# Two groups of small self-attention weight products trade places around the cross-attention scores

## The diff under test

On TensorE, the two query-key centring products (`wqkt`) go ahead of the scores, where the value and bias products (`wvt`, `fbias`) were, and those go behind the scores, where `wqkt` was. The product `wvo` moves from behind the scores to behind the last transposition of probabilities. On ScalarE, the copy of `wqkt` goes ahead of the three copies that wait for the bias product. Buffers, shapes and the number of instructions stay as they were.

```diff
@@ block.scalar
             nc.scalar.activation(q_raw[:, :], p_q[:, 0:T], ACT.Copy).then_inc(q_raw_ready, 1)
+            act.wait_ge(wqkt_ps, 1)
+            nc.scalar.activation(wqkt[:, :, :], p_wqkt.rearrange("p (i d) -> p i d", i=2), ACT.Copy,
+                                 scale=F_ROOT).then_inc(wqkt_ready, 1)
             act.wait_ge(bias_ps, 1)
             nc.scalar.activation(xbias[:, :], p_bias[:, 0:D], ACT.Copy).then_inc(xbias_ready, 1)
             nc.scalar.activation(wvt[:, :], p_wvt, ACT.Copy).then_inc(wvt_ready, 1)
...
-            act.wait_ge(wqkt_ps, 1)
-            nc.scalar.activation(wqkt[:, :, :], p_wqkt.rearrange("p (i d) -> p i d", i=2), ACT.Copy,
-                                 scale=F_ROOT).then_inc(wqkt_ready, 1)
             act.wait_ge(wvo_ps, 1)
             nc.scalar.activation(wvo[:, :], p_wvo, ACT.Copy).then_inc(wvo_ready, 1)
@@ block.tensor
-            nc.tensor.matmul(p_wvt, fwv, cm[:, :], start=True, stop=True)
-            nc.tensor.matmul(p_fbias, fwo, col("f_bv"), start=True, stop=True).then_inc(bias_ps, 1)
+            for i, w in enumerate((fwq, fwk)):
+                last = nc.tensor.matmul(p_wqkt[:, i * D:(i + 1) * D], w, cm[:, :], start=True, stop=True)
+            last.then_inc(wqkt_ps, 1)
             pe.wait_ge(q_raw_ready, 1)
             keep_warm("q", p_q)
...
                 last.then_inc(scores, 1)
-            for i, w in enumerate((fwq, fwk)):
-                last = nc.tensor.matmul(p_wqkt[:, i * D:(i + 1) * D], w, cm[:, :], start=True, stop=True)
-            last.then_inc(wqkt_ps, 1)
-            pe.wait_ge(fbias_ready, 1)
-            nc.tensor.matmul(p_wvo, wvt[:, :], fwo, start=True, stop=True).then_inc(wvo_ps, 1)
+            nc.tensor.matmul(p_wvt, fwv, cm[:, :], start=True, stop=True)
+            nc.tensor.matmul(p_fbias, fwo, col("f_bv"), start=True, stop=True).then_inc(bias_ps, 1)
...
             turn_probs(3)
+            pe.wait_ge(fbias_ready, 1)
+            nc.tensor.matmul(p_wvo, wvt[:, :], fwo, start=True, stop=True).then_inc(wvo_ps, 1)
             weigh_values(1)
```

## The program it belongs to

```python
x = x + mamba(layernorm(x), ...)                    # selective scan, 16 states
x = x + cross_attention(layernorm(x), ctx, ...)     # 16 heads of 8, masked in blocks of 32
# the last block:
q = h @ Wq + bq; k = h @ Wk + bk; v = h @ Wv + bv    # h = layernorm(x), one head
attn = softmax(q @ k.T / sqrt(128))
h = h + attn @ v @ Wo + bo
gates = softmax(h @ Wg + bg)                        # 8 experts, each relu MLP 128-512-128
x = x + h + sum_e gates[e] * (relu(h @ W1[e] + b1[e]) @ W2[e] + b2[e])
```

## Where the time went without the edit

| | |
|---|---|
| median of 3 runs | 67.22 us (66.6 to 67.44) |
| profiled execution, device time | 67.69 us |
| its span, slowest core | 65.6 us (cores: 64.0 to 65.6) |
| PE (TensorE matmul) busy | 59.3 us, 90% |
| PEld (TensorE weight load) busy | 47.7 us, 73% |
| DVE (VectorE) busy | 41.4 us, 63% |
| ACT (ScalarE) busy | 30.2 us, 46% |
| POOL (GpSimd) busy | 28.2 us, 43% |
| mean granted TensorE clock by core | 1.000 on six cores, 0.974 on cores 2 and 3 |

### Its profile

The page is one execution under the profiler, slowest core; times in us unless marked ns, Lnnn a source line. Parts: engine busy times, 40 slices in busy tenths (PEclk is TensorE's granted clock), DMA queues, the critical chain, the costliest instruction groups (busy, mean ns, idle before and its releaser), DMA issues.

```text
span 65.6 us, 1302 instructions; the slowest of 8 cores (64.0 to 65.6 us)
## 1 busy us (share of the span) xinstructions
PE 59.3 (90%) x437; PEld 47.7 (73%) x437; DVE 41.4 (63%) x127; ACT 30.2 (46%) x94; POOL 28.2 (43%) x56
## 2 busy tenths in 40 slices
PE   4998999959999998689999999999999999999910
PEld 1386778748888885454778786686589999999900
DVE  4545986998999999887353745144346555455560
ACT  2565097689959793023536500432036334443200
POOL 4698929999989998300020000011003994000000
PEclk9999999999999999999999997579999999999999
DMA  0929959798999973600000000000000000000001
GB/s 0 141 62 275 198 58 248 215 368 292 357 292 236 302 200 113 237 0 0 0 10 0 0 0 0 0 0 0 0 0 10 0 0 0 0 0 0 0 0 40
DMA packets 3674, 6.00 MB, mean 91 GB/s; under 512 B 466, under 2 KB 1236, under 8 KB 3668
## 3 DMA queue, kind: packets, MB, share of 16 engines
q1 hardware_dynamic: 3524, 5.88, 34.8%
q10 hardware_dynamic: 144, 0.05, 0.3%
HBM read 5.86 MB, written 0.07 MB: 90 GB/s over the span
## 4 chain that ended last, share of the span: by engine, by line
PE 63%; DVE 17%; DMA 7%; issue 6%; POOL 2%; SPq 1%; DVEq 0%; POOLq 0%
PE bank L918 11%; PE bank L910 10%; DVE hs L1049 8%; PE bank L585 7%; DMA wm<-in_w_mamba_dram 7%; PE bank L690 4%; PE bank L812 3%; PE bank L829 2%; POOL hs L401 2%; PE bank L614 2%; PE bank L697 2%; DVE acc L1152 2%; PE bank L820 2%; DVE du L1030 1%; PE bank L606 1%
## 5 line engine op out<-in xcount | busy, mean ns | idle before, releaser
L918 PE MATMUL bank<-x4t,w 128*128 128x128 f32 x64 | 12.2, 278 | 0.0
L910 PE MATMUL bank<-w,hid 128*128 128x128 f32 x64 | 11.9, 276 | 0.0
L585 PE MATMUL bank<-idle 128*128 128x512 bf16 (+2 forms) x29 | 10.0, 441 | 1.0 <-POOL idle L333 1.0
L563 ACT ACTIVATE hid<-bank,cv 128x128 f32<-128x128 f32 x16 | 5.9, 368 | 10.0 <-PE bank L918 10.0
L918 PEld LDWEIGHTS bank<-x4t,w 128*128 128x128 f32 x64 | 9.6, 192 | 0.4 <-DVE x4t L1139 0.4
L1161 DVE TENSOR_SCALAR hid<-bank,cv 128x128 f32<-128x128 f32 x16 | 5.6, 350 | 6.4 <-PE bank L918 6.4
L1049 DVE TENSOR_TENSOR_SCAN hs<-dA,bank 128x512 f32<-128x512 f32 x8 | 9.3, 1204 | 0.3 <-ACT dA L484 0.3
L910 PEld LDWEIGHTS bank<-w,hid 128*128 128x128 f32 x64 | 9.5, 192 | 0.0
L484 ACT ACTIVATE dA<-bank,negA 128x126 f32<-128x126 f32 x32 | 8.6, 388 | 0.2 <-DVE bank L1032 0.2
L690 PE MATMUL bank<-diag_bn,du_t 128*128 128x256 f32 x28 | 7.3, 389 | 0.3 <-DVE du_t L1041 0.3
L585 PEld LDWEIGHTS bank<-idle 128*128 128x128 bf16 x29 | 3.5, 128 | 3.2 <-issue 1.7
(11 more groups left out here) (244 smaller groups left out, 113.3 us busy)
## 6 DMA issues: line engine op xcount, KB each, us to landing
w<-in_W_dram SPq DMA_DIRECT2D x1, 2048.0 KB, 13.2
b2b<-in_b_dram SPq DMA_DIRECT2D x1, 512.0 KB, 6.0
ws<-in_w_self_dram SPq DMA_DIRECT2D x1, 260.0 KB
wm<-in_w_mamba_dram SPq DMA_DIRECT2D x2, 128.0 KB, 4.5
wc<-in_w_cross_dram SPq DMA_DIRECT2D x1, 256.0 KB, 3.6
wm<-in_w_mamba_dram SPq DMA_DIRECT2D x1, 161.0 KB, 4.1
X<-in_x_dram SPq DMA_DIRECT2D x1, 64.0 KB, 2.3
CT<-in_ctx_t_dram SPq DMA_DIRECT2D x1, 64.0 KB, 4.0
```

The source lines that it names most:

```text
L563: nc.scalar.activation(hid[:, f % 8, :], p_hid[f % 4][:, 0:T], ACT.Relu, bias=col("b1", f)).then_inc(hid_even, 1)
L585: nc.tensor.matmul(dst[:, 0:n * P], idle[:, :].to_broadcast([P, P]), idle[:, :].to_broadcast([P, n * P]), start=True, stop=True)
L910: nc.tensor.matmul(p_exp[e % 3][:, 0:D], hid[:, f % 8, :], w2[:, f, :], start=(f % FT == 0), stop=(f % FT == FT - 1)).then_inc(exp_ps, 1)
L918: nc.tensor.matmul(p_hid[f % 4][:, 0:T], w1[:, f // FT, (f % FT) * P:(f % FT + 1) * P], x4t[:, :], start=True, stop=True).then_inc(hid_ps, 1)
```

## On the chip

The kernel now needs 0.6% less time.

The kernel after takes 66.71 us (median of 20 executions, 66.35 to 67.33); the kernel before, beside it, takes 67.3 us (median of 20, 66.6 to 68.0). The ratio is 0.994, with a 95% interval from 0.9921 to 0.996: a real gain of 0.6%, inside the 2% on either side.

A forecast was written before the change was run, and what follows sets the result against it. The prediction took the chain through TensorE's never-resting queue, between scores and value weighing, as the bound. It summed 0.18 - 0.03 - 0.07 to about 0.1 us gained from 67.22 and forecast 67.0 us, range 66.4 to 67.6.

The forecast's parts named there:

- The queue, not the maximum, holds the first subtraction, so 0.18 us is gained.: Between scores and first subtraction of maxima: three small products end after the first maximum; with two there, about 0.18 us gained.
- The two query-key products ahead of the scores cost 0 to 0.05 us, most of it eaten by a warming matmul.: Ahead of the scores: query-key products replace value and bias, costing 0 to 0.05 us, mostly absorbed by a warming matmul.
- `wvo` shows with 0.05 to 0.1 us behind the last transposition.: Behind the last transposition: of wvo's 0.22 us, about 0.05 to 0.1 shows, since the weight load already waited 0.17 us.
- ScalarE's bias copies end just before the first exponential.: On ScalarE: three bias copies end near 34.6, just before the first exponential, which moves from 34.87 to about 34.7.
- The sum, about 0.1 us gained.: Cross attention, scores to weighing: 0.18 - 0.03 - 0.07, about 0.1 us gained, 0.15% of 67.22, everything later following rigidly.
- The clock could fall longer, but nothing in the change makes an idle gap.: TensorE's granted clock, already 0.974: could fall longer as the work mix changes, but no idle gap is made; no size given.
- The spread of the times, 66.6 to 67.44, moves the median more than the change.: Whole-kernel times before, spread from 66.6 to 67.44 us: this spread was to move the median more than the change.

## Looking back

### Why the prediction held its number and missed its cause

The main cause of the measured outcome is TensorE's granted clock, not the chain that the prediction added up. In the kernel before, the clock of one core or more fell to 0.50 for some microseconds around 40 us in 23 of 32 executions, which costs such a core 0.9 to 1.1 us: executions of before without such a core took 66.61 to 66.91 us, those with a single one 67.15 to 67.38. With the change this happened in 2 of 20. What makes it rare is the `wvo` product behind the last transposition of probabilities. Moved there alone, it gave 66.72 us against 67.19, with a low core in 2 of 10 executions against 14 of 19. The change with `wvo` put 1.8 us earlier gave 67.55 us, a low core in 4 of 4. With nothing moved, a matmul of zeros of 0.22 us added behind that transposition gave 66.73 against 67.19, no core low in 10 executions. The same matmul 1.8 us earlier gave 67.62 against 67.27, some core low in 9 of 10. A mere delay of what follows is not it: with the stretch from the query product to the key-query product changed by -0.02, +0.08 and +0.09 us the fall was rare, and with 0, +0.19 and +0.22 us it was frequent.

- *The queue, not the maximum, holds the first subtraction, so 0.18 us is gained.* Right in kind, too large. With `wvo` alone taken out of its old place the first exponential came 3.13 us after the query product and before 3.25: 0.12 us. The change itself shows the same 0.12 when counted from the scores (34.87 - 32.84 before, 34.70 - 32.79 after). Counted so, the subtraction's row began 0.22 us earlier, but beside its weight load, which before had run 0.11 us ahead of it (34.12 and 34.23); from the weight load to the exponential it is 0.75 us before and 0.74 after.
- *The two query-key products ahead of the scores cost 0 to 0.05 us, most of it eaten by a warming matmul.* Too small. The scores began 1.22 us after the query product before and 1.31 with the change. The warming matmul swallowed none of that: it stands in the same queue with the same length as before, so it started later by what was put ahead of it (1.00 us after the query product, and 0.91 before).
- *`wvo` shows with 0.05 to 0.1 us behind the last transposition.* Right, at the upper end: from that transposition to the key-query product took 1.30 us before and 1.40 after.
- *ScalarE's bias copies end just before the first exponential.* Right: the last began at 34.38 us and took 0.27, and the exponential began at 34.70. They did not hold it. It came 0.74 us after the first subtraction with the change (33.96 to 34.70), and also 0.74 with `wvo` alone moved (34.07 to 34.81), where the copies were long done.
- *The sum, about 0.1 us gained.* Wrong in sign for this stretch: 0.12 - 0.09 - 0.10 is a loss of 0.07, and the traces show 6.74 to 6.82 us. (The sum by its own terms was 0.08 us, which from 67.22 gives 67.1 and not the 67.0 that was forecast.) The gain of 0.6% (ratio 0.994, 0.9921 to 0.996) came from elsewhere. That 66.71 us lay inside the range of 66.4 to 67.6, and on the side of a gain, was luck: neither the chain's small loss nor the change of the clock stood in the sum.
- *The clock could fall longer, but nothing in the change makes an idle gap.* This is the step that failed. It named the clock only as a way to lose time, by a gap in TensorE's work. What the runs showed in its place is that the clock fell without a gap in PE's row, and that the change made such falls rare (a low core in 2 of 20 executions, against 23 of 32). Core 3 of before has PE busy for 2.00 of 2.00 us from 36 to 38 us and again from 38 to 40, and its clock fell just behind 40. (The ends of matmuls are modelled, so the row can hide short idle times; the longest one marked on the weight loads there is 0.17 us.) What the engine did in those four microseconds was, besides transpositions, 32 value-weighing products of 18 columns each and a few short ones, and 0.22 us of a full product ahead of the last 24 of them changed how often the clock fell.
- *The spread of the times, 66.6 to 67.44, moves the median more than the change.* The spread was read as noise, and it was mostly the effect itself: executions with a low core (67.15 us and more) and without one (66.91 and less). The clocks of the cores tell them apart in all 32 executions.

The Trainium skill, TensorE: Matmul & The Clock Gate, Part 1: The HAM clock gate, says that a monitor sets the array's clock by how busy the engine has been recently, at half or full rate, and that the outcome can vary from run to run with the phase at which a kernel meets the monitor. This case agrees on the two levels and on the variation: in the profiles only 0.50 and 1.00 stand for a stretch that holds no transition, and in one execution of before two of eight cores, with the same program, fell and six did not. That the phase decides which is not shown by any run here. The Trainium skill, TensorE: Matmul & The Clock Gate, HAM oscillation, puts the danger in gaps in which the engine idles, such as waits of microseconds for a DMA; here the clock fell where nothing of that length was, as the 2.00 of 2.00 us shows.

Why that place matters stays open in part. The product stands among thin products there, and it also fills a short wait (only 0.09 to 0.10 of its 0.22 us shows in the stretch), where 1.8 us earlier the whole 0.22 shows; no run separates the two. Why one core meets the fall and its neighbour doesn't was not isolated, and whether the swap by itself changes how often it comes isn't settled: 2 of 20 executions with it and 2 of 10 without it are too few.

### What to carry to other kernels

When times of a kernel fall into groups, look at the granted clock of each core before calling it spread: with eight cores and the slowest one counted, a fall that hits few cores decides most executions (here 46 of the 256 spans of 32 executions, and with them 23 of the 32 times). Where TensorE passes through a stretch of many small products, a full-sized product that must be done anyway is worth trying there, even at 0.1 us on the chain; a matmul of zeros in that place is a quick test of whether the clock is at stake. A filler matmul in front of a wait should not be counted on to absorb a delay ahead of it: here it passed on all 0.09 us.

### What the runs showed of the hardware that was not expected

- Work added to the critical queue made the kernel faster: 0.22 us of zeros, 0.09 us more from the query product to the key-query product, 0.4% less time (ratio 0.9961, 0.9928 to 0.9994). Its operands were all zero and it kept the clock up as the real product did.
- The place matters within 2 us: the same matmul of zeros at 35.1 us and at 37.2 us gave 9 of 10 and 0 of 10 executions with a low core.
- A matmul's row that starts together with its weight load gains less than its start says: with `wvo` gone from ahead of them, the subtractions of the maxima began 0.22 us earlier and the first exponential only 0.12.
- A core's fall of the clock needs no idle time that its PE row shows: 2.00 of 2.00 us busy twice in the four microseconds ahead of it.
